# Two groups of GpSimd scatters without the waits that spread them over their stage

**Profiler page.** The page is one execution under the profiler, slowest core; times in us unless marked ns, Lnnn a source line. Parts: engine busy times, 40 slices in busy tenths (PEclk is TensorE's granted clock), DMA queues, the critical chain, the costliest instruction groups (busy, mean ns, idle before and its releaser), DMA issues. The chain is left out here.

```text
span 4326.3 us, 47480 instructions
## 1 busy us (share of the span) xinstructions
PE 3182.7 (74%) x14357; PEld 2198.9 (51%) x14357; DVE 1981.4 (46%) x4740; ACT 1135.1 (26%) x2503; POOL 2005.8 (46%) x2031
## 2 busy tenths in 40 slices
PE   4777776966888888369956856228975994998966
PEld 3556565854444444259834543114552663445856
DVE  5444447824666666889952341000016336023332
ACT  3444441221222221259921110000012122012310
POOL 5666665664555555665555535770032652000032
PEclk9888888977888888679978987558987997999978
DMA  5454442004766776158831224003404113452434
GB/s 175 159 163 161 159 158 79 1 13 144 196 190 194 204 199 196 45 175 283 262 120 63 90 76 146 23 15 126 141 9 152 58 55 128 161 189 87 155 121 137
DMA packets 281944, 563.32 MB, mean 130 GB/s; under 512 B 61825, under 2 KB 184389, under 8 KB 281062
## 3 DMA queue, kind: packets, MB, share of 16 engines
q1 hardware_dynamic: 200358, 404.53, 27.8%
q0 software_dynamic: 81344, 155.76, 13.0%
HBM read 382.25 MB, written 177.86 MB: 129 GB/s over the span
## 5 line engine op out<-in xcount | busy, mean ns | idle before, releaser
L1288 PE MATMUL bank<-layer_gnn_h_nodes,layer_gnn_s_onehot_t 128*128 x1664 | 549.7, 459 | 115.6 <-issue 72.7
L155 POOL DMA_INDIRECT edge_weights<-shares,share_cell x416 | 464.7, 1117 | 236.9 <-issue 96.0
L146 POOL DMA_INDIRECT edge_counts<-repeats,count_cell x416 | 405.7, 975 | 362.8 <-SPq L2892 233.6
L1240 POOL DMA_INDIRECT layer_gnn_s_rows<-gat_rows,src_cols x416 | 401.6, 965 | 362.9 <-DMA kept_rows<-layer_gnn_s_rows 222.7
L527 POOL DMA_INDIRECT layer_gnn_sum_rows<-xn_rows,src_cols x416 | 418.6, 1006 | 198.7 <-issue 111.4
L2861 PE MATMUL bank<-layer_gnn_b_weights,xn_nodes 128*128 128x391 f32 x768 | 309.4, 542 | 241.5 <-issue 208.5
L1288 PEld LDWEIGHTS bank<-layer_gnn_h_nodes,layer_gnn_s_onehot_t 128*128 128x128 f32 x1664 | 318.1, 212 | 213.1 <-issue 138.8
L2861 PEld LDWEIGHTS bank<-layer_gnn_b_weights,xn_nodes 128*128 128x128 f32 x768 | 157.7, 206 | 392.8 <-issue 269.6
L1298 ACT ACTIVATE layer_gnn_s_enc<-bank 128x256 f32<-128x256 f32 x416 | 155.6, 385 | 591.8 <-PE bank L1281 352.2
L590 PE MATMUL bank<-layer_gnn_sum_onehot,layer_gnn_sum_rows 128*128 128x256 f32 x832 | 300.5, 447 | 0.9 <-issue 0.9
L1317 DVE TENSOR_TENSOR layer_gnn_s_mix<-bank,layer_gnn_s_enc 128x256 f32<-128x256 f32 x416 | 176.3, 424 | 257.3 <-PE bank L1288 126.7
(11 more groups left out here) (642 smaller groups left out, 5897.6 us busy)
## 6 DMA issues: line engine op xcount, KB each, us to landing
kept_rows<-layer_gnn_s_rows SPq DMA_DIRECT2D x104, 512.0 KB
layer_gnn_w_rows<-kept_rows SPq DMA_DIRECT2D x104, 512.0 KB
edge_weights<-layer_gnn_sum_zeros SPq DMA_DIRECT2D x56, 800.0 KB
layer_gnn_gcn_sum_counts<-edge_counts SPq DMA_DIRECT2D x50, 896.0 KB
layer_gnn_b_weights<-edge_weights SPq DMA_DIRECT2D x56, 782.0 KB
layer_gnn_s_dst_across<-in_dst_row SPq DMA_DIRECT2D x104, 256.0 KB
edge_counts<-layer_gnn_w_no_edges SPq DMA_DIRECT2D x25, 896.0 KB
layer_ffn_e_w<-in_l1f_w SPq DMA_DIRECT2D x16, 1024.0 KB
```

The lines of the kernel that those rows point to most:

```text
L146: nc.gpsimd.indirect_dma_start(g.counts, bass.IndirectOffsetOnAxis(ap=g.cell[:, t:t + 1].bitcast(U32), axis=0), g.repeats[:, t:t + 1], Non ...
L155: nc.gpsimd.indirect_dma_start(g.weights, bass.IndirectOffsetOnAxis(ap=g.share_cell[:, t:t + 1].bitcast(U32), axis=0), g.shares[:, t:t + 1 ...
L1240: nc.gpsimd.indirect_dma_start(rows[:, t % U, :], None, htable, bass.IndirectOffsetOnAxis(ap=g.srcc[:, t:t + 1].bitcast(U32), axis=0)).the ...
L1288: last = nc.tensor.matmul(g.ps[4 + t % 4][:, 0:D + HEADS], onehot_t[:, t % 4, k, :], hflat[:, ds(w * AW + (k * AW + HEADS), D + HEADS)], s ...
```

**Old kernel.**

- time, median of 3 runs: 4316.23 us (4314.14 to 4333.06)
- profiled execution, its own time: 4327.99 us
- profiled execution, span: 4326.3 us
- TensorE busy: 3182.7 us (74%)
- VectorE busy: 1981.4 us (46%)
- ScalarE busy: 1135.1 us (26%)
- GpSimd busy: 2005.8 us (46%)
- granted TensorE clock, mean: 0.85
- all 416 scatters of edge weights: 464.7 us busy, mean 1117 ns

**Task.**

```python
# layer 0 FFN: top-k tokens pass through a GELU FFN (256 -> 1024 -> 256)
h = jax.nn.gelu(jnp.einsum('bkd,dh->bkh', sel, w1) + b1)
y = jnp.einsum('bkh,hd->bkd', h, w2) + b2
...
# layer 1 graph layer: attention, then the weighted sum over the edges of each node
attn = ex / jnp.maximum(denom[dst], 1e-10)
out = jax.ops.segment_sum(h_src * attn[..., None], dst, num_segments=n)
...
# layer 2 graph layer: the edge weights that the scatters lay out as a table
msgs = edge_val[:, None] * h[edge_col]
agg = jax.ops.segment_sum(msgs, edge_row, num_segments=N)
```

**Change tried.** In two of the places that scatter edge weights, the helper that waits ahead of each scatter is replaced by the one that doesn't. Both helpers keep the wait for the landing of the scatter four before. Number, order and place of the scatters in GpSimd's program stay as they are.

```diff
@@ first FFN, GpSimd @@
                     nc.gpsimd.tensor_tensor(g.x[:, t, :], g.x[:, t, :], g.xn[:, t, :], ALU.add).then_inc(passed, 1)
-                place_weights_beside(nc, g, pool, PLACED[0], PLACED[1], hidden, 5, NF * (ROWS // G))
+                place_weights(nc, g, pool, PLACED[0], PLACED[1])
@@ weighted sum, GpSimd @@
             for t in range(ST):
                 nc.gpsimd.tensor_tensor(g.x[:, t, :], g.x[:, t, :], bias[:, :], ALU.add).then_inc(biased, 1)
-            place_weights_beside(nc, g, pool, PLACED[3], PLACED[4], summed, 1, PAIRS)
+            place_weights(nc, g, pool, PLACED[3], PLACED[4])
```

**After the run.** The edit cost 6.2% of the run time.

The change made the kernel slower: 4586.62 us (median, 4560.53 to 4617.16) against 4318.47 us for the kernel before on the same chips, ratio 1.0619 (95% interval 1.0584 to 1.0654), 268 us more. The profiled execution took 4613.18 us, span 4611.5 us against 4326.3 us, 285 us more. One later execution, 4620.46 us where the three others of its kernel took 4477.74 to 4498.94 us, is left out of that kernel's figures.

What follows compares the result with a forecast made beforehand. TensorE was taken to bound the first FFN, and TensorE, ScalarE and DMA engines to be nearly full in the weighted sum. 4316.2 - 4.8 (FFN scatter tail), nothing from the weighted sum, gave 4311.4 us; predicted 4311.5 us, range 4301 to 4323.

Steps and rivals of the forecast that it cites:

- TensorE bounds the first FFN: First FFN, where the change acts: TensorE bounds the stage, busy 38.58 of 40 us at a granted clock of 1.00.
- The scatters are nobody's input, so they count only by their tail at the end of the stage, 4.8 us: First FFN's end: last scatter 928.90 us, VectorE's last update 924.13 us; without waits scatters end near 905 us, saving 4.8 us.
- In the weighted sum what moves is DMA load, and 0.01 more of it does nothing: Weighted sum: scatters denser by half add about 0.01 to a DMA share of 0.86; VectorE's weighing doesn't wait for rows.
- this stage's term in the sum: Weighted sum: nothing gained, as GpSimd isn't last there; transposes and adds of 25 node tiles follow the loop.
- The strongest way to be slower: denser scatters delay the row loads, 4338 us: Weighted sum: delayed row loads make the loop DMA-bound, 10% of some 270 us, giving 4338 us; chance of slower 0.08.

**Why the prediction was wrong.**

The forecast was 4311.5 us (4301 to 4323) and no measurable difference; measured were 4586.62 us, 6.2% more than before. The main cause: GpSimd's indirect DMAs, when they follow each other every 1.27 us, hold up the issue of instructions on TensorE, ScalarE and VectorE (from about 18 us after the first of them on), and the removed waits had been what kept breaks in between. That costs 119 us in the first FFN and 164 us in the stretch with the weighted sum. For the FFN it is shown by a kernel whose scatters wait for no other engine's progress, but which runs four memsets (2.3 us) ahead of every tenth scatter: its FFN takes 246.6 us, against 244.9 us before and 364.1 us with the change. In the weighted sum the same kernel lost 49 us where the change lost 165 us, and one that waited at every tenth scatter for an earlier one to land lost 27 us there. The two stages are separate: with the waits removed in the FFN alone the kernel took 4432.9 us, and its weighted sum stayed at 287.5 us, against 286.6 us before.

- *TensorE bounds the first FFN.* Right for the kernel before (38.58 of 40 us busy), and for the changed one once its scatters are over (40.00 of 40 us). In between, from 800 to 840 us, it did 8 matmuls in 40 us.
- *The scatters are nobody's input, so they count only by their tail at the end of the stage, 4.8 us.* This is the step that failed. The tail did go: the scatters ended at 903.4 us instead of 928.9 us. But work that no one waits for still cost its neighbours 119 us. A dependency that isn't in the program was taken for no dependency at all.
- *In the weighted sum what moves is DMA load, and 0.01 more of it does nothing.* The estimate of the load holds (a share of 0.02 with 32 scatters in 40 us), and it was the wrong quantity: this stage's term in the sum, nothing, failed for the same reason as the FFN's and was the larger miss. The loop went from 286.6 us (first weighing to last matmul) to 451.4 us with the DMA engines all but idle in its slow part, at a share of 0.06 from 2120 to 2160 us.
- *The strongest way to be slower: denser scatters delay the row loads, 4338 us.* The right direction, by the wrong mechanism and 249 us short. With gathers that write nothing to DRAM in place of the scatters the kernel took 4623.07 us, so traffic to the table in DRAM doesn't explain it either.
- *What could have been read ahead.* The trace of the kernel before had the effect at full size in the layer 2 products: scatters without waits, and beside them one matmul every 2.80 us, each after 1.99 us of idle time put down to "issue", clock 0.50, 36 matmuls in 100 us (no run here changed that place). And what the change did to the FFN's scatters could be seen as well: for much of the stage they stood in tens with 2.2 us between the tens, and it took those gaps away.

The granted clock fell to 0.50, its lower level of 1.2 GHz, where TensorE had been starved, and came back to 1.00 when it was fed. That made a matmul 0.59 us long instead of 0.38 us in places, but TensorE stood idle for most of that time, so the clock followed the loss and did not make it.

How dense is too dense was bracketed for the FFN by mean spacing: 1.27 us (the change), 1.32 us (a gap of 0.7 us at every eighth) and 1.40 us (a small memset at each) lose 119, 118 and 112 us, which hardly differ, as the FFN without breaks took 364.1 us in one execution and 371.5 us in another; 1.48 us (four memsets at every tenth) loses 2 us, and 1.47 us (the kernel before, 103 scatters from 745 to 895 us) is the measure for all of them. Whether the mean or the length of the longest gap decides isn't separated by these. The weighted sum wants more room. Over its 148 scatters the mean spacing was 1.85 us in the kernel before, 1.76 us with a wait for landing at every tenth, 1.63 us with four memsets at every tenth, 1.57 us with a small memset at each or a larger one at every eighth, and 1.32 us in the changed kernel; it lost nothing, 27, 49, 44 and 48, and 165 us. Beside the row loads the landing of earlier scatters sets part of this spacing, so there it isn't a cause by itself. In the changed kernel a scatter's own duration stayed at its median of 961 ns.

What is in the way inside the chip stays open. The fetch of instructions is an obvious suspect: one of the two DMA queues that carry instructions (q8) moved 6 packets between 740 and 910 us before and 2 after (packets, MB, share). Before:

```profile
q8 instruction: 6, 0.10, 0.3%
```

After:

```profile
q8 instruction: 2, 0.03, 0.1%
```

Fewer packets follow from slower progress as well, and the trace speaks for that reading. This queue's packets of 16 KiB start at 744.28 and 770.27 us before, and at 741.19 and 855.03 us after. Between the two, TensorE did 90 matmuls before and 93 after (busy times by stretch, before and then after):

```profile
744.00:770.00 26.00, 21.56 (x90) 18.25 (x89) 26.00 (x39) 6.67 (x16) 16.43 (x18) 0.91 0.02 1
```

```profile
741.00:855.00 114.00, 25.46 (x93) 19.00 (x93) 74.25 (x114) 6.48 (x14) 86.59 (x91) 0.59 0.02 1
```

So the next packet came at about the same place of TensorE's program, and it moved no slower. Counted in the one microsecond in which it starts, it took 8.0% of 16 engines before (770 to 771 us; 1.28 us for one packet) and 7.8% after (855 to 856 us; 1.25 us):

```profile
q8 instruction: 1, 0.02, 8.0%
```

```profile
q8 instruction: 1, 0.02, 7.8%
```

The late matmuls began at 757 us, between the two packets, and were as late after the second had moved. That speaks against a starved fetch for TensorE; for the other engines it isn't settled. The Trainium skill, page "Runtime: NRT & Kernel Launch", section "Instruction fetch mechanics", says that each engine's sequencer fetches its code by a DMA queue of its own in blocks of 16 KiB, and that crossing a block is mostly hidden. Queue q8 agrees with the blocks (2.08 MB in 127 packets); the trace's other instruction queue, q14, moved 0.94 MB in 115 packets, about 8 KiB each. Every timed execution of this case was also recorded by the profiler, so whether the recording takes part in holding the engines up stays open too.

A contention that was ruled out from the trace: VectorE's ranking operations took 1876 ns before and 1873 ns after on average, and the scatters 0.96 us in both. The Trainium skill, page "SBUF — State Buffer", section "Who interferes with whom", has VectorE's two-port modes starve GpSimd's descriptor writing; here the scatters kept their pace and the other engines lost theirs, so it isn't this.

**What to carry to other kernels.**

Indirect DMAs on GpSimd that run beside other work need gaps even if nobody waits for them: in this kernel one in 1.27 us all but stopped the other engines, and one in 1.5 us, with a gap of 2.5 us at every tenth, cost the FFN nothing and the weighted sum 49 us. Before a throttle is removed, look in the same trace for a place where the same instruction already runs without one, and read what the others do there. Idle time put down to "issue" at an even beat, on several engines at once and with operations of unchanged length, suggests that instructions come late, and then neither the DMA share nor the dependencies explain the time.

**What the runs showed of the hardware that was not expected.**

- Beside unbroken indirect DMAs, TensorE issued one matmul with its weight load every 2.80 us (1.99 us of it idle, before, layer 2 products; 2.21 us idle, gathers in the FFN), and ScalarE one GELU every 11.2 us. In the changed kernel's FFN the spacings were near multiples of 0.7 us: 0.70, 1.4, 2.8 and 11.2 us.
- It takes a while to set in and to go: the scatters of the FFN began at 739.24 us and matmuls were late from about 757 us on; the last one ended at 903.4 us, and TensorE was busy without a gap from 920.6 us on.
- Direction and target don't matter: 128 values of 4 bytes read from DRAM into SBUF held the others up as much as the writes did (375.4 against 364.1 us for the FFN, one execution of each), and beside scatters of 2-byte values the matmuls came every 2.80 us as well.
